# An eight-head graph attention layer: destination rows by gathers on POOL, or by loads of 128 nodes and a one-hot product inside a pipeline of four stages

## The chip, the cores and the metric

One core of one Trainium2 chip runs the whole program. The metric is the device time of one execution in microseconds (us). TensorE is called PE here (its loading of the stationary operand PEld), VectorE DVE, ScalarE ACT, GpSimd POOL and SyncE SP.

## What is computed

The graph has 3125 nodes with 256 features and 53125 edges sorted by destination. Seven layers run one after the other: an attention layer with 8 heads and edge features (layer 0), four layers that sum over edges (1 to 4) and two attention layers with 4 heads (5 and 6). The change concerns layer 0:

```python
h = (x @ W.T).reshape(n, 8, 32)
alpha = jnp.einsum('ehd,hd->eh', h[src], a_src) + jnp.einsum('ehd,hd->eh', h[dst], a_dst)
enc = jax.nn.relu(edge_attr @ edge_W.T + edge_b).reshape(-1, 8, 32)
alpha = alpha + jnp.sum(enc * h[dst], axis=-1)
alpha = jnp.where(alpha >= 0, alpha, 0.2 * alpha)
ex = jnp.exp(alpha - segment_max(alpha, dst)[dst])
out = segment_sum(h[src] * (ex / segment_sum(ex, dst)[dst])[..., None], dst) + bias
```

So each edge needs the row of its source (for its message) and the row of its destination (for the score, through a product with `enc`).

## The kernel before

Before each layer, `node_pe` and its partners make a table in DRAM: for each node its 256 transformed features and, in attention layers, its scores (272 floats in layer 0). The edges are cut into 416 tiles of 128, and 8 tiles make a group, so each layer is a loop over 52 groups. The engines run their own programs and meet at semaphores; each waits in the order in which its program is written.

In layer 0 (`edge_pe` L395, `edge_act` L705, `edge_dve` L824, and parts of the SP and POOL programs) one group goes like this. POOL gathers destination rows (`drows`, L1367, 8 gathers of 128 rows, in two halves that are freed by `drows_free`) and source rows (`rows`, L1377, 8 gathers, two buffers). PE multiplies 4 edge attributes by `w_edge` (`encode`, L470) into two PSUM buffers, DVE multiplies that by the destination rows (L919), sums within each head (L924) and adds the rest of the score (L927, L954), and takes the leaky maximum (L956, `al_ready`). Then comes the segment maximum: PE turns the scores (L482), DVE scans forward and backward (L964, L965), the tiles' ends are carried across (L972 to L980, L486, L487, L492), the maximum is formed and subtracted (L983 to L990, `shift_ready`), PE turns the result back (L495), ACT takes the exponential (L725, L727). DVE forms messages (L905, 8 operations), and PE sums them by destination with a one-hot matrix from ACT (L717, L721; `tile_sums`, L404, L408), 32 + 16 matrix products in the trace's count. DVE adds the sums of the group before into `acc` (L840, L842) after the next scores are ready.

Layers 5 and 6 (`gat_pe`, `gat_act`, `gat_dve`) have the same steps for 4 heads in another order: in step g the scores of group g+1 go through their maximum while the messages of group g are formed (L1057, two operations) and summed (L577), with four source buffers. The destination's scores there come by a one-hot product: SP loads the destination's rank within a tile (`high_row`), DVE compares it with the partition's number (L1012), PE multiplies (L541).

A float32 matrix product is two MATMUL records in the trace, so "x8" at L577 are four products.

## Time and profile before

| | us |
|---|---|
| median of 3 runs (5507.58 to 5520.36) | 5510.82 |
| the profiled execution, its own time | 5494.46 |
| its span, first to last instruction | 5492.4 |
| layer 0's loop, first to last addition of a group | 135.0 to 1162.6 |
| the rest of the span, layers 1 to 6 | 1162.6 to 5492.4 |

The page gives the busy time of each engine over the whole span. The groups by line give what one instruction takes. The timeline gives start, duration and, in brackets, the idle time before an instruction and what ended it. A name with q (SPq, DVEq) is the engine's sequencer.

### The profile page before, as it was taken

The page shows a single profiled execution, that of the slowest core. Times are in us where ns is not written, and L with a number is a line of the kernel's source. Part 1 is how long each engine was busy: PE and PEld are TensorE (multiplying, and loading weights), DVE is VectorE, ACT ScalarE, POOL GpSimd, SP SyncE. Part 2 cuts the span into 40 slices and gives each one's busy share as a digit, 9 for nine tenths or more (in the row PEclk, how much of TensorE's full clock was granted, in tenths as well). Part 3 has the DMA queues.
Part 4 walks back from the last instruction along what each step waited for, and adds up shares of the span by engine and source line. Part 5 has one row for each costly group of instructions (what it writes and reads, how often), then busy time and mean ns, then how long its engine had stood idle before and what let it go on. Part 6 is the DMA issues. An engine that isn't in the chain of part 4 may idle for free.

```text
span 5492.4 us, 66855 instructions
## 1 busy us (share of the span) xinstructions
PE 3655.0 (67%) x16350; PEld 2679.7 (49%) x16351; DVE 2261.1 (41%) x6651; ACT 1016.6 (19%) x2763; POOL 3362.7 (61%) x3409
## 2 busy tenths in 40 slices
PE   4878787776566656666666555665587776577764
PEld 3666666654444444444444334444355554455543
DVE  2666666653222222222222332222265555555554
ACT  2222212222000100001000110000243332333332
POOL 3777777721777467773777217774277772777740
PEclk8666666666777887778777767777687776777765
DMA  4433434411333233332333113332255551555520
GB/s 125 113 112 113 112 112 113 112 43 32 105 104 105 80 99 104 105 104 74 105 105 104 44 36 105 105 105 67 78 145 143 138 143 51 153 147 143 147 80 19
DMA packets 332933, 553.52 MB, mean 101 GB/s; under 512 B 175666, under 2 KB 211562, under 8 KB 332306
## 3 DMA queue, kind: packets, MB, share of 16 engines
q0 software_dynamic: 160384, 449.20, 28.8%
q1 hardware_dynamic: 172386, 102.66, 7.0%
q14 instruction: 123, 1.01, 0.1%
q8 instruction: 40, 0.66, 0.1%
HBM read 521.42 MB, written 30.20 MB: 100 GB/s over the span
## 4 chain that ended last, share of the span: by engine, by line
POOL 43%; issue 19%; PE 18%; DVE 12%; DMA 5%; ACT 2%; DVEq 2%; SPq 0%; POOLq 0%; ACTq 0%
POOL rows L1377 40%; PE ps L701 3%; POOL drows L1367 3%; PE ps L577 3%; PE ps L470 2%; PE ps L688 2%; DMA drows<-table,dst_idx 2%; DMA rows<-table,src_idx 2%; PE ps L666 2%; PE ps L672 2%; DVE rows L905 1%; PE ps L650 1%; PE ps L678 1%; DVE rows L1057 1%; DVE inv L1158 1%
## 5 line engine op out<-in xcount | busy, mean ns | idle before, releaser
L1377 POOL DMA_INDIRECT rows<-table,src_idx x2912 | 2944.2, 1011 | 1446.4 <-issue 872.2
L414 PE MATMUL ps<-rows,attr 128*128 128x256 f32 x3328 | 1175.0, 530 | 772.1 <-DMA rows<-table,src_idx 501.8
L414 PEld LDWEIGHTS ps<-rows,attr 128*128 128x128 f32 x3328 | 899.6, 277 | 1014.1 <-DVE attr L833 567.7
L842 DVE TENSOR_TENSOR acc<-acc,ps 128x256 f32 x260 | 108.6, 418 | 1513.6 <-PE ps L421 1513.6
L1367 POOL DMA_INDIRECT drows<-table,dst_idx x416 | 394.3, 948 | 209.4 <-issue 116.7
L775 ACT ACTIVATE rows<-ps 128x256 f32<-128x256 f32 x208 | 79.7, 383 | 2055.4 <-PE ps L414 2055.4
L833 DVE TENSOR_SCALAR attr<-iota,local 128x128 f32<-128x128 f32 x1664 | 353.8, 302 | 199.6 <-issue 184.0
L470 PE MATMUL ps<-w_edge,attr 4*128 4x256 f32 x832 | 304.1, 524 | 76.7 <-DVEq L923 69.1
L577 PE MATMUL ps<-rows,attr 128*128 128x260 f32 x832 | 313.4, 528 | 33.7 <-DVE rows L1057 33.7
L577 PE MATMUL ps<-rows,w_roots 128*128 128x260 f32 x832 | 312.6, 527 | 25.4 <-DVE rows L1057 25.1
L404 PE MATMUL ps<-rows 128*128 128x128 f32 x1664 | 307.8, 370 | 0.0
L404 PEld LDWEIGHTS ps<-rows 128*128 128x128 f32 x1664 | 297.9, 282 | 1.3
L470 PEld LDWEIGHTS ps<-w_edge,attr 4*128 4x128 f32 x832 | 204.2, 257 | 137.4 <-DVEq L923 78.5
L1057 DVE TENSOR_TENSOR rows<-rows 128x1024 f32<-128x1024 f32 x208 | 250.2, 1203 | 2.4 <-ACT rows L752 1.3
L577 PEld LDWEIGHTS ps<-rows,attr 128*128 128x128 f32 x832 | 201.0, 259 | 88.5 <-DVE rows L1057 40.0
L577 PEld LDWEIGHTS ps<-rows,w_roots 128*128 128x128 f32 x832 | 201.7, 260 | 81.3 <-DVE rows L1057 35.5
L701 PE MATMUL ps<-w_table,rows 128*128 128x256 f32 (+2 forms) x700 | 190.2, 435 | 60.6 <-DVE rows L1182 36.5
L717 ACT ACTIVATE rows<-iota,local 128x128 f32<-128x128 f32 x416 | 127.1, 387 | 486.1 <-DVEq L879 486.1
L701 PEld LDWEIGHTS ps<-w_table,rows 128*128 128x128 f32 x700 | 150.3, 219 | 92.7 <-DVE rows L1182 37.5
L666 PE MATMUL ps<-rows,mean_w 128*128 128x512 f32 (+1 forms) x160 | 87.9, 725 | 110.8 <-DVE rows L1185 44.0
L905 DVE TENSOR_TENSOR rows<-rows,ps 128x256 f32<-128x256 f32 x416 | 142.4, 415 | 46.4 <-ACT ps L727 46.4
L742 ACT ACTIVATE w_roots<-iota,local 128x128 f32<-128x128 f32 x416 | 127.2, 388 | 184.3 <-DVEq L1100 184.3
(213 smaller groups left out, 4158.2 us busy)
## 6 DMA issues: line engine op xcount, KB each, us to landing
drows<-in_tiles SPq DMA_DIRECT2D x104, 512.0 KB
rows<-table,src_idx POOLq DMA_INDIRECT x2912
table<-rows SPq DMA_DIRECT2D x20, 640.0 KB, 3.3
drows<-table,dst_idx POOLq DMA_INDIRECT x416, 2.8
table<-rows SPq DMA_DIRECT2D x10, 660.0 KB, 3.4
pens<-pen_rows SPq DMA_DIRECT2D x104, 48.1 KB
table<-rows SPq DMA_DIRECT2D x5, 680.0 KB, 3.4
gat_pen_row<-pen_ends SPq DMA_DIRECT2D x208, 0.1 KB
```

The costliest lines, as they stand in the source:

```text
L404: ins = mm(sum_ps[par % 2 if kind == "sum" else 0][f], lhs[:, f * P:(f + 1) * P], hot, start=k == 0, stop=k == T - 1)
L414: ins = mm(node_ps[par % 2], sum_hot[:, par % 2, k, :], src_rows(l, par)[:, k, 0:D], start=k == 0, stop=k == T - 1)
L470: ins = mm(enc_ps[q][:, j, :], attr[:, par, k * P:(k + 1) * P], w_edge[:, :], start=True, stop=True)
L577: ins = mm(gat_node_ps[par], gat_hot[par][:, k, :], src_rows(l, b)[:, k, 0:D + H], start=k == 0, stop=k == T - 1)
L666: ins = mm(wide(0)[:, lo:lo + n], mean_w[:, :], v[:, f, lo:lo + n], start=f == 0, stop=f == 1)
L701: ins = mm(ps[:, b, 0:w], x[:, f, k * P:(k + 1) * P], w_table[s + 1][:, f, 0:w], start=f == 0, stop=f == 1)
L742: ins = nc.scalar.activation(gat_hot[par][:, k, :], iota[:, 0:P], ACT.Abs, scale=-1.0, bias=local[:, bass.ds(g * T + k, 1)])
L833: return V.tensor_scalar(hot, iota[:, 0:P] if w is None else iota[:, bass.ds(w * P, P)], local[:, bass.ds(g * T + k, 1)], None, ALU.is_equal)
L905: V.tensor_tensor(msg[:, k, :].rearrange("p (h d) -> p h d", h=H), src_rows(l, par)[:, k, 0:D].rearrange("p (h d) -> p h d", h=H), ex_ps[p ...
L1057: V.tensor_tensor(x[:, :, 0:D].rearrange("p t (h d) -> p t h d", h=H), x[:, :, 0:D].rearrange("p t (h d) -> p t h d", h=H), x[:, :, D:D + ...
L1367: pool.indirect_dma_start(drows[:, k // 4, k % 4, :], None, tables[l][:, :], bass.IndirectOffsetOnAxis(ap=dst_idx[:, g * T + k:g * T + k + ...
L1377: pool.indirect_dma_start(src_rows(l, par)[:, k, :], None, tables[l][:, :], bass.IndirectOffsetOnAxis(ap=src_idx[:, g * T + k:g * T + k + ...
```

## The change

Layer 0 gets the form of layers 5 and 6. Source rows have four buffers. POOL no longer gathers destination rows: destinations are sorted, so all destinations of a tile lie within 128 consecutive nodes of the table, and SP loads these 128 rows for each tile (`spans`, one buffer per tile, 8 loads in a group, each with an address that SP reads from `tile_base`). DVE makes the one-hot matrix (`edge_turned`) from the ranks that SP loads (`high_row`), and PE multiplies it by `spans`, which gives the destination's row for each edge in PSUM (`h_ps`, two banks, one buffer for a pair of tiles). The attributes and `w_edge` are split into three bf16 parts each in the setup, so that `encode` becomes one bf16 product over 36 rows into `enc_ps` (one bank); ACT takes its positive part into SBUF (`encoded`), and DVE multiplies and sums per head (`products`). The penalties of the segment maximum come from the tables that layers 5 and 6 already use.

In step g the scores of group n = g+1 go through their maximum, the messages of group g are formed and summed, and the score products of group m = g+2 are made at the end of the step in four pairs of tiles: pairs 0 and 1, then the rescale factors of n and the turned sums of g, then pairs 2 and 3.

```diff
-ROW_BUFS = [2 if k[0] == "gat_edge" else SUM_BUFS for k in LAYERS]
+ROW_BUFS = [SUM_BUFS] * NL
...
+            def score_inputs(m, j, h, q):
+                par, turn = pair_of(j, h)
+                if q == 0:
+                    pe.wait_ge(attr_landed[par], 16 * (turn + 1))
+                if not (q == 0 and isinstance(m, int) and m == 0):
+                    pe.wait_ge(enc_copied, 4 * m + q)
+                for i in range(2):
+                    k = 2 * q + i
+                    ins = mm(enc_ps[:, i, :], attr[:, par, k * P:(k + 1) * P], w_enc[:, :], start=True, stop=True)
+                ins.then_inc(enc_ready, 1)
+                if q == 0:
+                    pe.wait_ge(edge_turned_ready, m + 1)
+                pe.wait_ge(span_landed[q], 32 * (m + 1))
+                if not (q == 0 and isinstance(m, int) and m == 0):
+                    pe.wait_ge(prod_ready, 4 * m + q)
+                for i in range(2):
+                    k = 2 * q + i
+                    ins = mm(ps[:, i, 0:TW], edge_turned[:, par, k, :], spans[:, k, :], start=True, stop=True)
+                ins.then_inc(h_ready, 1)
...
+            def step(g, h, j):
+                n = None if is_last(g) else g + 1
+                m = None if n is None or is_last(n) else n + 1
+                of_m = (m, *next_group(j, h, 2))
+                if n is not None:
+                    turn_scores(n)
+                sums(g, j, 0, range(0, 4))
+                if n is not None:
+                    edges(n)
+                sums(g, j, 1, range(4, 6))
+                if n is not None:
+                    carries(n)
+                sum_tiles(j % 2, j, range(6, 8)).then_inc(node_ready, 1)
+                if n is not None:
+                    turn_back(n)
+                if m is not None:
+                    score_inputs(*of_m, 0)
+                    score_inputs(*of_m, 1)
+                if n is not None:
+                    rescales(n)
+                turn_sums(g, j)
+                if m is not None:
+                    score_inputs(*of_m, 2)
+                    score_inputs(*of_m, 3)
...
+            def encoded(m, q):
+                at = 4 * m + q
+                act.wait_ge(enc_ready, at + 1)
+                if not (isinstance(at, int) and at < 2):
+                    act.wait_ge(prod_ready, at - 1)
+                nc.scalar.activation(enc[:, q % 2, :, :], enc_ps, ACT.Relu).then_inc(enc_copied, 1)
...
+            def products(m, q):
+                at = 4 * m + q
+                dve.wait_ge(enc_copied, at + 1)
+                dve.wait_ge(h_ready, at + 1)
+                V.tensor_copy(er[:, 2 * q:2 * q + 2, :], h_ps[:, :, D + 8:D + 16]).then_inc(er_copied, 1)
+                V.tensor_tensor(prod[:, q % 2, :, :], enc[:, q % 2, :, :], h_ps[:, :, 0:D], ALU.mult).then_inc(prod_ready, 1)
+                dve.wait_ge(prod_ready, at + 1)
+                V.tensor_reduce(grid(al)[:, 2 * q:2 * q + 2, :], prod[:, q % 2, :, :].rearrange("p t (h d) -> p t h d", h=H),
+                                AX.X, ALU.add).then_inc(reduced, 1)
+            def edge_scores(n, b, h):
+                dve.wait_ge(reduced, 4 * n + 4)
+                dve.wait_ge(er_copied, 4 * n + 4)
+                ch.then(V.tensor_tensor(grid(al), grid(al), er[:, :, :], ALU.add))
+                rows_landed(dve, l, b, h)
+                ch.then(V.tensor_tensor(grid(al), grid(al), src_rows(l, b)[:, :, D:D + H], ALU.add))
+                V.scalar_tensor_tensor(al3[:, 0:TH], al[:, 0:TH], 0.2, al[:, 0:TH], ALU.mult, ALU.max).then_inc(al_ready, 1)
...
+            def step(g, h, j):
+                n = None if is_last(g) else g + 1
+                m = None if n is None or is_last(n) else n + 1
+                of_n, of_x = next_group(j, h, 1), next_group(j, h, 3)
+                if n is not None:
+                    edge_scores(n, *of_n)
+                messages(g, j, 0)
+                if not (isinstance(g, int) and g == 0):
+                    add_group(g - 1, (j - 1) % 2)
+                if n is not None:
+                    scans(n, *of_n)
+                messages(g, j, 1)
+                if n is not None:
+                    carry(n, of_n[0] % 2)
+                rescale_node(g, j % 2)
+                if n is not None:
+                    maxima(n, of_n[0] % 2)
+                if m is not None:
+                    for q in range(4):
+                        products(m, q)
+                    if not is_last(m):
+                        turned_hots(m + 1, *of_x)
...
+            for k in range(PARTS):
+                for j in range(PARTS):
+                    at = 4 * (PARTS * k + j)
+                    sp.dma_start(attr_parts[at:at + 4, :].rearrange("c (b n) -> (c b) n", n=ATTR), attr_part[:, k, :]).then_inc(aside, 16)
+                sp.dma_start(w_edge_parts[k], w_edge_part[:, k, :]).then_inc(aside, 16)
+            sp.wait_ge(aside, ASIDE)
...
+            def edge_tables(x, h, par):
+                early = isinstance(x, int)
+                if not early:
+                    sp.wait_ge(edge_turned_ready, x - 1)
+                sp.dma_start(high_row[:, par, :], in_tiles[bass.ds(x, 1), :].partition_broadcast(P)).then_inc(high_landed[par], 16)
+                if not early:
+                    sp.wait_ge(enc_ready, 4 * x - 4)
+                sp.dma_start(attr[:, par, :], attr_parts[:, bass.ds(x * T * P, T * P)]).then_inc(attr_landed[par], 16)
+                for q in range(4):
+                    if not (early and x == 0):
+                        sp.wait_ge(h_ready, 4 * x + q - 3)
+                    for k in (2 * q, 2 * q + 1):
+                        node = sp.value_load(tile_base[0:1, bass.ds(x * T + k, 1)], min_val=0, max_val=NPAD - P)
+                        sp.dma_start(spans[:, k, :], tables[0][bass.ds(node, P), :]).then_inc(span_landed[q], 16)
+                sp.wait_ge(seg_free, x + 1)
+                sp.dma_start(pens[0:T * 8, par, :], pen_rows[bass.ds(x * T, T), :].unsqueeze(1).broadcast_to([T, 8, PENS])
+                             ).then_inc(seg_landed[par], 16)
+                for j in range(2):
+                    at = (2 * par + j) * 8 * SLOTS
+                    sp.dma_start(edge_pen_row[0:1, at:at + 8 * SLOTS].rearrange("o (h s) -> o h s", h=8)[:, :, 1 - j:SLOTS - j],
+                                 pen_ends[j:j + 1, bass.ds(x * T, T)].unsqueeze(1).broadcast_to([1, 8, T])
+                                 ).then_inc(seg_landed[par], 16)
...
-                    if kind == "gat_edge":
-                        for k in range(T):
-                            if k % 4 == 0 and g > 0:
-                                wait_alone(pool, drows_free, 2 * g - 1 + k // 4)
-                            pool.indirect_dma_start(
-                                drows[:, k // 4, k % 4, :], None, tables[l][:, :],
-                                bass.IndirectOffsetOnAxis(ap=dst_idx[:, g * T + k:g * T + k + 1], axis=0)
-                                ).then_inc(dst_landed[k // 4], 16)
...
+            for rest, part_of in ((attr_rest, attr_part), (w_edge_rest, w_edge_part)):
+                for k in range(PARTS):
+                    ch.then(V.tensor_copy(part_of[:, k, :], rest))
+                    if k < PARTS - 1:
+                        ch.then(V.tensor_tensor(rest, rest, part_of[:, k, :], ALU.subtract))
```

## Rows read from the trace of the kernel before

**Rows 1.** The page: the span, and the chain that ended last by line.
```profile
span 5492.4 us, 66855 instructions
...
POOL rows L1377 40%; PE ps L701 3%; POOL drows L1367 3%; PE ps L577 3%; PE ps L470 2%; PE ps L688 2%; DMA drows<-table,dst_idx 2%; DMA rows<-table,src_idx 2%; PE ps L666 2%; PE ps L672 2%; DVE rows L905 1%; PE ps L650 1%; PE ps L678 1%; DVE rows L1057 1%; DVE inv L1158 1%
```

**Rows 2.** Instructions of L842: count, min/median/max ns, first and last start.
```profile
L842 DVEq ALU_OP  x52: 40/40/45, 135.0 to 1162.6; - x52
```

**Rows 3.** Groups by form, 0 to 1100 us: busy us, mean ns | idle before, releasers.
```profile
L1377 POOL DMA_INDIRECT rows<-table,src_idx x398 | 388.0, 975 | 121.2 <-issue 119.7 <-DVEq L929 1.5
L1367 POOL DMA_INDIRECT drows<-table,dst_idx x400 | 378.9, 947 | 204.5 <-issue 111.8 <-DMA table<-rows 83.0 <-DVEq L929 9.7
...
L919 DVE SCALAR_TENSOR_TENSOR rows<-ps,drows 128x512 f32<-128x512 f32 x198 | 126.6, 678 | 64.3 <-DMA drows<-table,dst_idx 64.3
L924 DVE TENSOR_REDUCE al<-rows 128x16 f32<-128x512 f32 x198 | 125.0, 670 | 0.0
...
L721 ACT ACTIVATE rows<-rows,unit 128x1024 f32<-128x1024 f32 x49 | 56.3, 1148 | 1.6
```

**Rows 4.** Stretches: length, busy us (count) PE PEld DVE ACT POOL, PEclk, DMA share, GB/s.
```profile
400.00:600.00 200.00, 158.96 (x794) 128.57 (x792) 138.16 (x458) 42.24 (x137) 151.88 (x159) 0.67 0.40 112
4000.00:4500.00 500.00, 393.46 (x2671) 271.28 (x2670) 286.77 (x851) 193.54 (x595) 397.68 (x336) 0.77 0.54 142
602.00:603.00 1.00, 0.49 (x4) 0.20 (x2) 0.00 (x0) 1.00 (x5) 0.72 (x1) 0.50 0.43 139
605.00:606.00 1.00, 1.00 (x4) 0.81 (x3) 1.00 (x2) 0.00 (x0) 0.69 (x2) 0.50 0.29 91
4303.00:4304.00 1.00, 0.56 (x1) 0.50 (x2) 0.90 (x3) 0.00 (x0) 1.00 (x1) 0.50 0.94 300
4310.00:4311.00 1.00, 0.69 (x4) 0.25 (x2) 0.93 (x5) 0.27 (x1) 0.94 (x1) 1.00 0.48 131
```

**Rows 5.** Groups by form, 3950 to 5400 us (layers 5 and 6): busy us, mean ns | idle.
```profile
L1377 POOL DMA_INDIRECT rows<-table,src_idx x830 | 958.0, 1154 | 255.2 <-issue 240.7 <-DVEq L1101 14.5
```

**Rows 6.** Timeline of two steps of layer 5, at two clocks: start us, us, instruction.
```profile
4301.84 0.19 DVE L1019 TENSOR_TENSOR al<-ps,rows 128x32 f32<-128x32 f32 x1 [2.79 <-DMA rows<-table,src_idx]
...
4303.44 3.83 PE L577 MATMUL ps<-rows,attr 128*128 128x260 f32 x8 [0.67 <-DVE rows L1057]
...
4310.69 0.20 DVE L1049 TENSOR_SCALAR rescale<-ps,segmax 4x1 f32<-4x1 f32 x1
...
4312.97 0.19 DVE L1019 TENSOR_TENSOR al<-ps,rows 128x32 f32<-128x32 f32 x1 [1.42 <-DMA rows<-table,src_idx]
...
4314.58 2.02 PE L577 MATMUL ps<-rows,w_roots 128*128 128x260 f32 x8 [0.78 <-DVE rows L1057]
...
4318.60 1.14 PE L577 MATMUL ps<-rows,w_roots 128*128 128x260 f32 x4
...
4319.95 0.20 DVE L1049 TENSOR_SCALAR rescale<-ps,segmax 4x1 f32<-4x1 f32 x1
4320.08 0.73 DVE L1012 TENSOR_SCALAR attr<-drows,rank 128x1024 bf16<-128x1024 f32 x1
...
4321.56 0.60 PE L571 MATMUL ps<-rescale_e,head_of 4*128 4x1 f32 x4
...
4322.49 0.42 PE L591 MATMUL ps<-ident,w_roots 128*4 128x128 f32 x1
```

**Rows 7.** Timeline of one group of layer 0.
```profile
609.74 0.20 DVE L990 TENSOR_SCALAR rescale<-ps,segmax 8x1 f32<-8x1 f32 x1
...
610.09 0.34 PE L495 MATMUL ps<-ident,shifted 64*128 64x64 f32 x1 [1.44 <-DVE rescale L990]
...
619.47 0.22 DVE L954 TENSOR_TENSOR al<-al,rows 128x64 f32<-128x64 f32 x1 [0.23 <-DVE al L927]
619.84 0.22 DVE L956 SCALAR_TENSOR_TENSOR al<-al 128x64 f32<-128x64 f32 x1
```

**Rows 8.** The timeline of SP's sequencer in layer 5: two loads, one after the other.
```profile
4311.65 1.43 SPq L1284 DMA_DIRECT2D gat_pen_row<-pen_ends  x2
```

**Rows 9.** The page: issues, KB each, median us from issue to landing.
```profile
table<-rows SPq DMA_DIRECT2D x20, 640.0 KB, 3.3
```

**Rows 10.** Setup: DVE's timeline at 28 us.
```profile
28.78 1.88 DVE L1449 TENSOR_TENSOR rT<-rT 104x516 f32<-104x516 int32 x3
```

More of the change, by code:

```diff
@@ L190, in gnn_program @@
         resch_ps = ps[0:8, 5, 388:389]
-        ex_ps = [ps[:, 6 + p, 0:64] for p in range(2)]
         er_ps = ps[:, 4, 0:4 * T]
@@ new lines, in hot @@
+            def hot(g, par, half):
+                if half == 0:
+                    if isinstance(g, int) and g == 0:
+                        act.wait_ge(consts, CONSTS)
+                        act.wait_ge(aside, ASIDE)
+                    else:
+                        act.wait_ge(windows_done, g - 1)
+                for k in range(4 * half, 4 * half + 4):
+                    ins = nc.scalar.activation(edge_hot[par][:, k, :], iota[:, 0:P], ACT.Abs, scale=-1.0,
+                                               bias=local[:, bass.ds(g * T + k, 1)])
+                if half == 1:
+                    ins.then_inc(hot_step, 1)
+                    act.wait_ge(hot_step, g + 1)
+                    nc.scalar.activation(edge_hot[par], edge_hot[par], ACT.Relu, scale=-1.0, bias=unit[:, :]).then_inc(onehot_ready, 1)
@@ L734, in gat_act @@
+            hot(0, 0, 0)
+            hot(0, 0, 1)
+            for q in range(4):
+                encoded(0, q)
+            for q in range(3):
+                encoded(1, q)
+            weights(0, 0)
+            encoded(1, 3)
+            rescales(0, 0)
+            gat_loop(act, step)
         def gat_act(act, l):
@@ new lines, in maxima @@
+            def maxima(n, par):
+                dve.wait_ge(scans_ready, n + 1)
+                ch.then(V.tensor_tensor(segmax[0:TH, :], fwd[0:TH, :], bwd[0:TH, :], ALU.max))
+                dve.wait_ge(carryT_ready, n + 1)
+                for j in range(2):
+                    ch.then(V.scalar_tensor_tensor(segmax[0:TH, :], pens[0:TH, par, P + 1 + j * P:2 * P + 1 + j * P],
+                                                   carry_ps[0:TH, j:j + 1], segmax[0:TH, :], ALU.add, ALU.max))
+                V.tensor_tensor(shifted[0:TH, :], alT_ps[0:TH, :], segmax[0:TH, :], ALU.subtract)
+                V.tensor_scalar(rescale[0:H, :], carry_ps[0:H, 0:1], segmax[0:H, 0:1], 0.0, ALU.subtract,
+                                ALU.min).then_inc(shift_ready, 1)
+                dve.sem_inc(seg_free, 1)
@@ new lines, in edge_dve @@
+            ch.then(V.memset(edge_row[:, :], 0.0))
+            ch.then(V.memset(edge_row[0:1, 0:HS].rearrange("o (h s) -> o h s", h=H)[:, :, 0:1], -BIG))
+            ch.then(V.memset(edge_row[0:1, HS:2 * HS].rearrange("o (h s) -> o h s", h=H)[:, :, T:SLOTS], -BIG))
+            turned_hots(0, 0, 0)
+            for q in range(4):
+                products(0, q)
+            turned_hots(1, 1, 0)
+            edge_scores(0, 0, 0)
+            scans(0, 0, 0)
+            products(1, 0)
+            products(1, 1)
@@ new lines, in edge_dve, with sum_dve, make_onehot, add_window @@
+            carry(0, 0)
+            products(1, 2)
+            maxima(0, 0)
+            products(1, 3)
+            turned_hots(2, 2, 0)
+            ch.flat()
+            stepping(dve, ch, step, EDGE_STEPS)
+            add_group(NG - 1, 1)
+        def sum_dve(dve, l, turns, sum_turns):
+            V = nc.vector
+            node_reg = dve.alloc_register(f"node{l}")
+            def make_onehot(g, k, w, par):
+                return V.tensor_scalar(sum_hot[:, par % 2, k, :], iota[:, 0:P] if w is None else iota[:, bass.ds(w * P, P)],
+                                       local[:, bass.ds(g * T + k, 1)], None, ALU.is_equal)
+            def add_window(node, par):
+                win = acc[:, :, bass.ds(node, P)]
+                return V.tensor_tensor(win, win, sums_ps[par % 2], ALU.add)
+            def add_group(g, par):
@@ L994, in edge_dve, with hot_group, step @@
-            V.memset(edge_row[:, :], -BIG)
-            ch.then(V.memset(pen_row[:, :], -BIG))
-            group_loop(dve, step, per=CHAIN_STEPS[kind], chain=ch)
-            add_group(NG - 1)
+                dve.sem_inc(rows_free, 1)
+            def hot_group(g, par):
+                for k in range(T):
+                    make_onehot(g, k, None, par).then_inc(tile_ready, 1)
+            def step(g, h, par):
+                if not is_last(g):
+                    hot_group(g + 1, par + 1)
+                add_group(g, par)
```

632 lines of the change are left out of this document (302 added, 330 removed).

## The prediction

> **What bounds the kernel now.** I read the page first: 40% of the chain that ended last is POOL issuing gathers of source rows, 3% its gathers of destination rows [rows 1]. The change touches layer 0 alone, so the stage to look at is its loop. Its 52 additions of a group start between 135.0 and 1162.6 [rows 2]: (1162.6 - 135.0) / 51 = 20.15 us per step. The groups by form for that stretch show why. POOL issues 398 + 400 gathers, busy for 388.0 + 378.9 us and idle ahead of them for 121.2 + 204.5 us, of which 83.0 is the wait for the table at the start [rows 3]. That is (1092.6 - 83.0) / 798 = 1.265 us for each, and 16 in a step make 20.2 us. So POOL alone fills the step, and everything else (PE 0.79 busy, DVE 0.69 [rows 4]) runs beside it. That is the point to see: an edit that halves POOL's work uncovers whatever chain lies underneath, and the question is how long that chain is in its new order.
>
> **What is removed.** Eight of the 16 gathers go: POOL needs 8 x 1.265 = 10.1 us per step. In layers 5 and 6 a gather takes (958.0 + 255.2) / 830 = 1.46 us [rows 5], which would make it 11.7. Either way POOL, now with four buffers and free to run ahead, is no longer the bound unless a step falls under 12 us. The two-record float32 encode, the denominators' 16 records and the seven penalty operations on DVE go too; they were beside POOL's work or are replaced below.
>
> **The new step: one chain through DVE and PE.** The first part (scores of n, messages and addition, scans, carry, maximum) is what layers 5 and 6 do already, so their steps price it. From L1019 to the end of L1049 it takes 4320.15 - 4312.97 = 7.2 us when PE is at its full clock and 4310.89 - 4301.84 = 9.05 when the first four products run at half clock, 3.83 us against 2.02 [rows 6]. I add 0.8: one more dependent addition (destination scores), 0.37 us from start to start as between L954 and L956 [rows 7], 0.15 for the wider scores, and some 0.3 for a carry of 72 places instead of 36 (an estimate; between nothing and twice that). That gives 8.0 at full and 9.85 at half clock.
>
> Then come the score products, and here the order of PE's program matters. `score_inputs(m, 0)` stands behind `turn_back(n)`, which waits for `shift_ready`, DVE's last operation of the first part. So PE can make nothing of the products ahead of time, and `h_ps` has one buffer: pair q+1 waits for DVE's product of pair q. What is queued behind that wait is all of PE's later work: the next pair, the rescale factors of n and the turned sums of g, for which ACT and DVE's next addition wait. Per pair:
> PE turns back: 609.74 + 0.20 to 610.43, 0.5 us [rows 7], once.
> Encode, two bf16 products of 256 columns: not in the trace. It lies between nothing and the pair of float32 products of 260 columns at L577, 1.14 [rows 6]; I take 0.3 at full and 0.6 at half clock, nearer the low end because it is one pass of a single record where float32 has two records. Only pairs 0 and 2 show it: for 1 and 3 it runs while DVE multiplies.
> Destination rows, two float32 products of 272 columns: 1.14 at full [rows 6], half of 3.83 = 1.9 at half clock.
> DVE's copy of the scores and its product: L919 has the same 128x512 with one side in PSUM, 0.68 [rows 3], and with the small copy and the hop 0.85. Its sum (L924, 0.67) falls under PE's next pair, except for the last.
> ACT's positive part of 128x512: half of L721's 1.148 [rows 3], some 0.6, hidden by the 1.14 of the destination rows; without that cover it would cost 0.6 a pair.
> So pair 0 takes 0.5 + 0.3 + 1.14 + 0.85 = 2.8 (3.85 at half clock), each other pair 0.15 + 1.14 + 0.85 = 2.15 (2.9).
> Between pairs 1 and 2 PE makes the rescale factors and turns the sums: L571 to L591, 4321.56 to 4322.91 = 1.35 [rows 6], and the encode 0.3; 1.0 of it runs beside DVE's product, so 0.65 more. At half clock the 1.35 becomes 1.35 to 2.7; I take 2.0, and with encode 0.6 that is 1.6 more.
> At the end: the last sum 0.67 with its wait 0.15, and `edge_turned`, 128x1024 like L1012, 0.73 [rows 6]: 1.55.
>
> At full clock throughout: 8.0 + 2.8 + 2.15 + 0.65 + 4.3 + 1.55 = 19.45. First part at half, the rest at full: 9.85 + 11.45 = 21.3. First part at half, pairs 0 and 1 at full, the rest at half: 9.85 + 2.8 + 2.15 + 1.6 + 5.8 + 1.55 = 23.75. Half throughout: 25.55.
>
> **Which clock.** The granted clock averages 0.67 in layer 0 and 0.77 in layer 5 [rows 4], between the levels 1.2 and 2.4 GHz. In layer 5 it stands at half after PE has waited for rows and through the first four products, and is full by 4310 [rows 4]; a step of the new loop begins the same way, since PE waits from the last pair over 1.55 + 0.97 us of DVE work and then for a message. So I take 9.85 for the first part. In layer 0 the clock was at half at 602, with PE busy for half of the microsecond, and still at 605 with PE busy throughout [rows 4]: it falls where PE works in pieces with gaps, and dense work takes a while to raise it. The new pairs are such pieces, 1.14 of work in 2.15. So I take full for pairs 0 and 1, behind the dense sums, and half for 2 and 3, behind the small turned pieces: 23.75 us.
> The Trainium skill (TensorE: Matmul & The Clock Gate, A second HAM failure mode: psum-queue depth-cycling) says that short idles between groups of matmuls, as PSUM banks are cycled, can make the clock swing between its levels. Rows 4 at 602 agree with it for gaps that come from waits; by the rule the step is 23.75, without it 21.3.
>
> **SP, the transfers and the setup.** SP now issues 13 loads in a step, 0.7 us each by L1284 [rows 8], 9.1 us, and reads 8 addresses. A pair's `spans` are free again when its product is done and are needed a whole step later, so the 3.3 us that a transfer of 640 KB takes to land [rows 9] is hidden; without that cover it would be the price. Behind SP's wait for `h_ready` stand the other pairs' loads and the penalties, needed a step later too. Bytes per step: 1.11 MB gathered, 1.11 in spans, 0.5 ranks, 0.2 other: 2.9 MB in 23.75 us is 122 GB/s, and layers 5 and 6 move 142 [rows 4]. I cost both at nothing.
> Setup: five passes of DVE over 1664 columns; L1449 takes 1.88 for 1540 [rows 10], so 2.0 each and 10 us, ahead of everything that waits for DVE there (half of it if copies run faster). Then nine stores of 426 KB, up to 9 x 2.1 = 19 us at the rate of rows 9, mostly beside the first table's products. I take 12 us, from 5 to 25.
>
> **Sum.** 51 x (23.75 - 20.15) = 184, and 12, is 196 us on the profiled execution's 5494.5 (span 5492.4 [rows 1] and 2.1 around it): 5690. The median of the runs lies 16 us above that execution; I forecast 5695.
>
> **Rivals.**
> Clock full from the score pairs on: 21.3 a step, 51 x 1.15 + 12 = +71, 5565. For it: the sums ahead of the pairs are dense. Against: the turned pieces between pairs 1 and 2.
> Clock full throughout: 19.45, 51 x (-0.70) + 12 = -24, 5471, faster. This is the one that ends on the other side; it decides from a step under 19.9. It needs PE never to be idle long at the start of a step, against what layer 5 shows at 4303.
> The chain is hidden and POOL bounds: 11.7 a step, -431 + 12, 5075. This is the step that a pipeline of four stages suggests; against it stands that the product of pair 0 waits for `shift_ready`. The Trainium skill (SBUF — State Buffer, SBUF: two separate sides) says that DVE operations using both port pairs keep GpSimd from writing descriptors. Rows 5 beside rows 3 agree, 1.46 against 1.265; by that rule this rival's step is 11.7, not 10.1.
> SP bounds: if reading an address costs over 1.8 us, 9.1 + 8 x 1.8 passes 23.75; at 2.5 it is 29.1 and 5960. The trace has no such read.
> Half clock throughout: 25.55, 5782.
>
> **How the numbers follow.** About 0.2% (11 us) can be told from no change. Forecast (23 to 24.5 a step) 0.45; full from the pairs on 0.20; full throughout 0.15; a step near 19.9, so no change, 0.08; POOL bound 0.05; half throughout 0.04; SP bound 0.03. Faster 0.20, same 0.08, slower 0.72. The range takes in the forecast with its setup of 5 to 25 and its unknown encode and carry, the rival at 5565, no change and half throughout: 5490 to 5790. It leaves out the faster cases and SP.
>
> **What would show it.** In the changed kernel's trace: gathers with long idle times ahead of them, released by DVE; a step of 23 to 24.5 us in the loop's additions; PE idle ahead of the second to fourth pair until DVE's product; DVE idle ahead of each product until PE; a granted clock of half over pairs 2 and 3. Wrong, if pair 0 starts before `shift_ready`, if the clock stays full over the pairs, or if PE waits for `spans`.

## The result and the profile after

| | before | after |
|---|---|---|
| median, us | 5510.89 (8 runs, 5506.96 to 5520.36) | 5693.3 (8 runs, 5670.66 to 5707.44) |
| ratio | | 1.0328, 95% interval 1.0311 to 1.0345 |
| span of the profiled execution, us | 5492.4 | 5706.7 |

The change makes the kernel 182 us slower, and 5695 was forecast. That the total came within 2 us is partly luck: the step on the clock did not come out, and several errors in the sum cancelled. This is told below.

The two spans differ by 214.3 us. By the first gather of each layer, the setup has 13.3 of it (104.1 against 90.8), layer 0 174.3 (its first gather to that of layer 1: 1541.7 - 104.1 = 1437.6 against 1354.1 - 90.8 = 1263.3), layer 6 18.2 (828.8 against 810.6, the same code), layers 1 to 5 8.5. The profiled execution of after lies 15 us above its median, that of before 16 below its own, so the medians differ by less.

The page of after, for rows 1 and 9: span, the chain that ended last by engine and by line, two of its DMA issues.
```profile
span 5706.7 us, 66763 instructions
...
POOL 39%; PE 27%; issue 16%; DVE 11%; DMA 3%; ACT 1%; DVEq 1%; SPq 1%; POOLq 0%; ACTq 0%
POOL rows L1535 39%; PE ps L483 5%; PE ps L447 5%; PE ps L763 3%; DMA rows<-table,src_idx 2%; PE ps L750 2%; DVE norm L964 2%; PE ps L728 2%; PE ps L734 2%; PE ps L639 1%; DVE rows L1015 1%; PE ps L712 1%; PE ps L740 1%; PE ps L438 1%; PE ps L477 1%
...
rT<-table SPq DMA_DIRECT2D x416, 136.0 KB, 2.1
...
attr_parts<-acc SPq DMA_DIRECT2D x9, 416.0 KB
```
The destination gathers have left the chain; their rows now come by 416 loads of `spans` (the tile is named rT, in whose memory it lies). L1535 issues the gathers of all seven layers.

The additions of a group in after (count, min/median/max ns, first and last start), for rows 2:
```profile
L1032 DVEq ALU_OP  x52: 40/40/47, 171.6 to 1349.6; - x52
```
By these additions, which the forecast went by, a step is (1349.6 - 171.6) / 51 = 23.10 us, against 20.15 before. The last two intervals, 10.05 and 6.75 us, have no score products to make; without them a step is some 23.7.

The groups by form of after, 0 to 1400 us, for rows 3 (busy us, mean ns | idle before, releasers):
```profile
L1535 POOL DMA_INDIRECT rows<-table,src_idx x416 | 450.9, 1084 | 837.8 <-DVEq L1059 628.0 <-issue 113.5 <-DMA table<-rows 96.3
...
L447 PE MATMUL ps<-rT,attr 128*128 128x272 f32 x832 | 311.4, 508 | 68.8 <-DVE norm L964 66.9 <-DMA rT<-table 1.9
...
L966 DVE TENSOR_REDUCE al<-norm 128x16 f32<-128x512 f32 x208 | 142.7, 686 | 7.2
L964 DVE TENSOR_TENSOR norm<-rT,ps 128x512 f32<-128x512 f32 x208 | 140.9, 677 | 0.0
...
L963 DVE COPY er<-ps 128x16 f32<-128x16 f32 x208 | 36.4, 175 | 328.0 <-PE ps L447 328.0
```
POOL now waits 628 us for DVE to free buffers; in rows 3 its gathers waited for DVE 1.5 and 9.7 us. DVE waits 328 us ahead of the copies of the pairs, always for PE's destination rows (L447), and PE waits for `spans` 1.9 us in the whole layer.

One step of after by the timeline, for rows 6 and 7 (start us, us, instruction [idle before <-releaser]):
```profile
712.05 0.75 DVE L955 TENSOR_SCALAR attr<-high_rows,rank 128x1024 f32<-128x1024 f32 x1
714.87 0.23 DVE L973 TENSOR_TENSOR al<-al,er 128x64 f32<-128x64 f32 x1 [2.06 <-issue]
...
716.92 3.90 PE L483 MATMUL ps<-rows,rT 128*128 128x265 f32 x8 [0.65 <-DVE rows L1015]
...
718.94 2.15 POOL L1535 DMA_INDIRECT rows<-table,src_idx  x1 [13.64 <-DVEq L1059]
719.07 1.19 DVE L1015 TENSOR_TENSOR rows<-rows 128x1024 f32<-128x1024 f32 x1
...
721.39 0.94 POOL L1535 DMA_INDIRECT rows<-table,src_idx  x1 [0.30 <-issue]
...
722.05 2.14 PE L483 MATMUL ps<-rows,rT 128*128 128x265 f32 x4
...
725.79 0.20 DVE L1007 TENSOR_SCALAR rescale<-ps,segmax 8x1 f32<-8x1 f32 x1
...
726.69 0.37 PE L472 MATMUL ps<-ident,shifted 64*128 64x64 f32 x1
...
727.42 1.89 PE L447 MATMUL ps<-rT,attr 128*128 128x272 f32 x4
...
729.41 0.18 DVE L963 COPY er<-ps 128x16 f32<-128x16 f32 x1 [3.43 <-PE ps L447]
...
730.33 1.16 PE L447 MATMUL ps<-rT,attr 128*128 128x272 f32 x4 [0.70 <-DVE norm L964]
...
731.59 0.17 DVE L963 COPY er<-ps 128x16 f32<-128x16 f32 x1 [0.69 <-PE ps L447]
```
This is the chain that was forecast: pair 0's rows are made only behind L1007 and L472, and the pairs alternate, PE waiting 0.70 for DVE's product and DVE 0.69 for PE's rows. The sums (L483) run at half clock, 3.90 and 2.14; pair 0 behind them still takes 1.89, and pair 1 1.16, full clock. Three of its rows are used further down: the 2.06 us ahead of L973, and the gather of 2.15 beside L1015.

Pair 2 in a step of the other kind (same view):
```profile
658.18 2.18 PE L447 MATMUL ps<-rT,attr 128*128 128x272 f32 x4
660.46 0.17 DVE L963 COPY er<-ps 128x16 f32<-128x16 f32 x1 [3.06 <-PE ps L447]
```
Here the destination rows take 2.18 instead of 1.16.

Stretches of after, for rows 4 (length, busy us (count) PE PEld DVE ACT POOL, PEclk, DMA share, GB/s): the loop, then a first part and the pairs behind it, for either kind of step.
```profile
300.00:1300.00 1000.00, 749.27 (x2649) 432.61 (x2648) 546.18 (x1386) 290.23 (x799) 367.76 (x336) 0.69 0.44 124
641.00:651.00 10.00, 7.74 (x29) 4.63 (x29) 6.68 (x21) 4.04 (x11) 5.09 (x5) 0.70 0.44 140
651.00:666.00 15.00, 11.29 (x34) 6.19 (x34) 6.66 (x15) 3.08 (x9) 3.66 (x4) 0.59 0.40 111
715.50:727.00 11.50, 10.47 (x31) 6.12 (x32) 6.13 (x18) 3.80 (x10) 6.53 (x6) 0.50 0.36 111
727.00:738.00 11.00, 7.83 (x34) 4.41 (x32) 6.00 (x13) 3.08 (x10) 2.30 (x3) 0.91 0.47 122
```
The clock swings from part to part. In the first step the first part stands at 0.70 and the pairs at 0.59; in the second the first part is at half throughout, 0.50, and the pairs are nearly full, 0.91.

The parts of a step, as means over 50 steps of the timeline (the starts of L973 and of the four copies L963, the ends of L1007 and of the fourth sum L966); "full" and "half" are typical steps whose pairs run at that clock:

| part | forecast | mean | pairs full (31 steps) | pairs half (19 steps) |
|---|---|---|---|---|
| first part, L973 to the end of L1007 | 9.85 | 10.60 | 11.1 | 9.9 |
| to the copy of pair 0 | 1.95 | 2.22 | 2.1 | 1.9 |
| to that of pair 1 | 2.15 | 2.54 | 2.18 | 3.17 |
| to that of pair 2 | 4.5 | 3.32 | 2.56 | 4.54 |
| to that of pair 3 | 2.9 | 2.56 | 2.18 | 3.17 |
| to the end of the sums | 2.4 with the next | 1.49 | 1.49 | 1.49 |
| to the next L973 | | 1.00 | 0.58 | 0.58 |
| sum | 23.75 | 23.7 | 22.1 | 24.8 |

The forecast's terms are moved to these marks: pair 0's 2.8 ended behind the 0.85 of copy and product, and the end's 1.55 began there, so 2.8 - 0.85 = 1.95 and 1.55 + 0.85 = 2.4.

### The profile page after: what moved, and what is told of

Its sections match the earlier page's. It is cut to its first block, busy times and chain, and to the rows that moved or that the text cites. A ratio compares the mean times of both kernels' runs of the same rounds, so it can differ in the third digit from the quotient of the medians.

```text
span 5706.7 us, 66763 instructions
## 1 busy us (share of the span) xinstructions
PE 3767.0 (66%) x15466; PEld 2551.6 (45%) x15467; DVE 2222.6 (39%) x5990; ACT 1150.7 (20%) x3023; POOL 3036.8 (53%) x2993
## 4 chain that ended last, share of the span: by engine, by line
POOL 39%; PE 27%; issue 16%; DVE 11%; DMA 3%; ACT 1%; DVEq 1%; SPq 1%; POOLq 0%; ACTq 0%
POOL rows L1535 39%; PE ps L483 5%; PE ps L447 5%; PE ps L763 3%; DMA rows<-table,src_idx 2%; PE ps L750 2%; DVE norm L964 2%; PE ps L728 2%; PE ps L734 2%; PE ps L639 1%; DVE rows L1015 1%; PE ps L712 1%; PE ps L740 1%; PE ps L438 1%; PE ps L477 1%
## 5 line engine op out<-in xcount | busy, mean ns | idle before, releaser
L1535 POOL DMA_INDIRECT rows<-table,src_idx x2912 | 3012.4, 1034 | 2195.1 <-issue 860.2
L1115 DVE TENSOR_TENSOR acc<-acc,ps 128x256 f32 x208 | 87.8, 422 | 1521.8 <-PE ps L567 1521.8
L483 PE MATMUL ps<-rows,rT 128*128 128x265 f32 x832 | 369.2, 603 | 36.2 <-DVE rows L1015 36.2
L447 PE MATMUL ps<-rT,attr 128*128 128x272 f32 x832 | 311.4, 508 | 68.8 <-DVE norm L964 66.9
L483 PEld LDWEIGHTS ps<-rows,rT 128*128 128x128 f32 x832 | 228.9, 295 | 109.9 <-DVE rows L1015 43.3
L447 PEld LDWEIGHTS ps<-rT,attr 128*128 128x128 f32 x832 | 175.4, 234 | 154.4 <-issue 126.3
L779 ACT ACTIVATE rT<-iota,local 128x128 f32<-128x128 f32 x416 | 127.2, 388 | 344.2 <-DVEq L1058 344.2
L963 DVE COPY er<-ps 128x16 f32<-128x16 f32 x208 | 36.4, 175 | 328.0 <-PE ps L447 328.0
L792 ACT ACTIVATE rT<-ps 128x512 f32<-128x512 f32 x208 | 123.6, 594 | 180.2 <-PE ps L438 178.6
```

The source lines that it names most:

```text
L447: ins = mm(ps[:, i, 0:TW], edge_turned[:, par, k, :], spans[:, k, :], start=True, stop=True)
L483: ins = mm(edge_node_ps[par], edge_hot[par][:, k, :], src_rows(l, b)[:, k, 0:D + H + 1], start=k == 0, stop=k == T - 1)
L779: ins = nc.scalar.activation(edge_hot[par][:, k, :], iota[:, 0:P], ACT.Abs, scale=-1.0, bias=local[:, bass.ds(g * T + k, 1)])
L792: nc.scalar.activation(enc[:, q % 2, :, :], enc_ps, ACT.Relu).then_inc(enc_copied, 1)
L1535: pool.indirect_dma_start(src_rows(l, par)[:, k, :], None, tables[l][:, :], bass.IndirectOffsetOnAxis(ap=src_idx[:, g * T + k:g * T + k + ...
```

## Experiments

Steps below are means over the same stretch of the loop, from one start of the leaky maximum (behind L973 and L975 in after) to the next: 23.71 us in after, 20.25 in before. Every ratio is to runs of before on the same chip. The profiled execution of after lies 15 us above its median, so its steps are too long by some 0.3 us (15 over 50 steps, an estimate), and differences of that size show nothing.

**The clock: `fill`.**
```diff
+            def fill(j, count):
+                for _ in range(count):
+                    mm(ps[:, 7 - j % 2, 392:512], ident[:, :], iota[:, 0:120], start=True, stop=True)
...
+                if q % 2 == 1:
+                    fill(j, 2)
                 pe.wait_ge(span_landed[q], 32 * (m + 1))
...
                     turn_scores(n)
+                    fill(j, 2)
...
                     score_inputs(*of_m, 3)
+                    fill(j, 10)
```


> The changed kernel, with float32 products of 128x120 on PE whose results nobody reads, put where PE only waits: two ahead of the destination rows of pairs 1 and 3, ten after pair 3, two before the sums. Theory (the clock): in the changed kernel's trace a step whose clock is full throughout takes 20.3 us, one with the first part at half 22.1, one with the pairs at half 24.7 to 25.2, and the mean of 50 is 23.7, with some 0.5 of it for the turn of DVE's loop. With PE kept busy most steps should be of the first kind: 20.3 + 0.5 = 20.8, so 50 x 2.9 = 145 us less, 5550, a ratio to before of about 1.007. Rival (the waits alone make the step long, the clock follows them): no gain, or a loss by what the added products delay: 5690 to 5750, 1.033 to 1.043.

Measured: 5536.74 us, 1.0073 (1.0056 to 1.009), a step of 20.17. The loop's stretch in the same view as above:
```profile
300.00:1100.00 800.00, 696.14 (x3727) 475.84 (x3728) 511.62 (x1296) 279.58 (x749) 343.12 (x313) 0.95 0.50 143
```
Work that nobody needs takes 3.5 us off the step, as much as the change had lost. The granted clock rises from 0.69 to 0.95, 39 of 50 first parts take 7.9 to 8.4, and in 46 steps the pairs take 2.18, 2.56 and 2.18. So what the low clock costs in after is as large as its loss, and the clock falls with PE's gaps, since filling them raises it. A first part at full clock takes what the forecast had for it, 8.0. The 20.3 us that the expectation calls a step at full clock throughout were steps of after whose first part stood at 0.73 and 0.82.

**PE's order: `first`.** The edit of PE's step, then that of ACT's.
```diff
+                if m is not None:
+                    score_inputs(*of_m, 0)
                 if n is not None:
                     turn_scores(n)
...
-                    score_inputs(*of_m, 0)
                     score_inputs(*of_m, 1)
...
+                if m is not None:
+                    encoded(m, 0)
                 if n is not None:
                     hot(n, b % 2, 0)
```


> The changed kernel with one step of the order altered: the encode and destination rows of pair 0 stand at the start of the step in PE's program (ahead of turn_scores) and the positive part of pair 0 ahead of the one-hot in ACT's, instead of behind turn_back and weights. Theory (pair 0 is late only because of PE's order): the 1.9 to 2.3 us between the end of L1007 and the copy of pair 0 go to about 0.1, 50 x 1.9 = 95 us less: 5600, a ratio of 1.016. Rival (the 1.6 us of PE only move to the start of the step, where the scores wait behind them): within 20 us of the changed kernel, 1.029 to 1.036.

Measured: 5534.02, 1.0064 (1.0047 to 1.008), a step of 20.48. The timeline around the end of the maximum in one step (L1009 and L965 are L1007 and L963 of after):
```profile
1081.96 0.20 DVE L1009 TENSOR_SCALAR rescale<-ps,segmax 8x1 f32<-8x1 f32 x1
1082.09 0.15 DVE L965 COPY er<-ps 128x16 f32<-128x16 f32 x1
```
The copy follows without a wait: the 2.2 us are gone. The gain is larger than expected, 3.2 a step, since the first part too became shorter, 10.60 to 9.75 on the mean. The granted clock over it rose from 0.60 to 0.74, now that PE starts the step with work.

**The single buffer: `double`.**
```diff
-        h_ps = ps[:, 0:2, 0:TW]
+        h_ps = [ps[:, b, 0:2 * D].rearrange("p (t d) -> p t d", t=2) for b in range(2)]
...
-                    pe.wait_ge(prod_ready, 4 * m + q)
+                    pe.wait_ge(prod_ready, 4 * m + q - 1)
...
-                    ins = mm(ps[:, i, 0:TW], edge_turned[:, par, k, :], spans[:, k, :], start=True, stop=True)
+                    ins = mm(h_ps[q % 2][:, i, :], edge_turned[:, par, k, :], spans[:, k, 0:D], start=True, stop=True)
```


> The changed kernel with two buffers for the destination rows of a pair: the product is made over 256 columns of the table row instead of 272, so that a pair fits one PSUM bank, and the two banks are used in turn. Left out by that: the destination's part of the score (the copy to er is still made, of other columns of the same size). Theory (single buffer: each pair waits for the product before it): pairs 1 to 3 now take 2.18, 2.56 and 2.18 us at full clock and 3.17, 4.54 and 3.17 at half; with two buffers DVE sets them, 0.18 + 0.68 + 0.69 = 1.55 each, plus the rescale factors and turned sums that still stand between: about 2 us less per step at full clock and 4 at half, 50 x 2.5 = 125 us, 5570, a ratio of 1.01. Rival (the clock: shorter pairs leave PE idle for longer elsewhere and more steps run at half clock): less than 60 us gained, 1.022 or more.

Measured: 5547.19, 1.0093 (1.0076 to 1.011), a step of 20.62. The four copies of a step:
```profile
219.36 0.17 DVE L963 COPY er<-ps 128x16 f32<-128x16 f32 x1 [2.06 <-PE ps L447]
220.77 0.17 DVE L963 COPY er<-ps 128x16 f32<-128x16 f32 x1
223.26 0.17 DVE L963 COPY er<-ps 128x16 f32<-128x16 f32 x1 [1.01 <-PE ps L447]
224.67 0.17 DVE L963 COPY er<-ps 128x16 f32<-128x16 f32 x1
```
From copy to copy it is 1.41, 2.49 and 1.41 in every step but the first, so pairs 1 and 3 no longer wait and pair 2 waits only behind the rescale factors and turned sums. The first part stays at 10.63. The buffer was a cost of its own, as forecast: at full clock the three pairs take 5.31 instead of 6.92, 1.6 us less. The other half of the 3.1 us gained goes with the clock, as no step of `double` has its pairs at half, against 19 of 50 in after.

**POOL: `halfg`.**
```diff
-                    for k in range(T):
+                    for k in range(4 if l == 0 and g >= ROW_BUFS[0] else T):
                         pool.indirect_dma_start(
                             src_rows(l, par)[:, k, :], None, tables[l][:, :],
...
```


> The changed kernel, in layer 0 with 4 of the 8 source gathers of a group from the fifth group on (the other four tiles keep old rows, so half of the messages are left out). Theory (POOL has left the path): no change, 1.029 to 1.037 of before, because POOL's gathers already wait 12 to 14 us in a step for free buffers. Rival (the gathers still cost, by their transfers or by slowing DVE): each gather less saves up to 1.3 us, at most 5 us a step; even a tenth of that is 25 us, 1.028 or less.

Measured: 5671.94, 1.0318 (1.0297 to 1.0339), where after has 1.0328 (1.0311 to 1.0345). The step of its profiled execution is 23.19 against 23.71, but the executions of after themselves spread over 37 us, 0.7 a step. So half of the gathers are worth at most some 0.5 us a step, and perhaps nothing.

**One part of the change alone: `no_dst`** (the kernel before).
```diff
-                dve.wait_ge(dst_landed[hf], 64 * (g + 1))
+                dve.wait_ge(dst_landed[hf], 64)
...
-                    if kind == "gat_edge":
+                    if kind == "gat_edge" and g == 0:
...
```


> The kernel before with one part of the change alone: from the second group on the destination rows are not gathered (DVE multiplies by the rows of the first group, so the scores are of other data), and nothing else is touched. Theory (POOL's 16 gathers at 1.265 us fill the step of 20.15, PE and DVE run beside it): with 8 gathers the step falls to what PE needs, busy 0.79 of 20.15 = 16 us, or to POOL's 8 x 1.265 to 1.46 = 10.1 to 11.7 with two buffers' waits in between: 14 to 17 us, 51 x (-3 to -6) = -155 to -310 us, 5200 to 5350, a ratio of 0.945 to 0.972. Rival (a chain of the old order lies just under POOL's, so the gathers were never worth much): less than 1 us a step, 0.99 or more.

Measured: 5438.63, 0.9865 (0.9849 to 0.9882), a step of 18.85. Its gathers by form, 100 to 1100 us:
```profile
L1375 POOL DMA_INDIRECT rows<-table,src_idx x416 | 407.1, 979 | 554.4 <-DVEq L910 436.9 <-issue 117.4
```
The theory had 14 to 17 us. POOL waits 437 us for rows that DVE frees, so a chain of the old order lies 1.4 us under POOL's 20.25. The gathers did bound the kernel before, but in the old order taking half of them away could bring 1.4 us a step and no more.

**Both waits at once, and two buffers with nothing left out: `two_first`, `two`.** Both have this part:
```diff
+        edge_er_ps = [ps[:, 7 - b, 272:336].rearrange("p (t h) -> p t h", t=T) for b in range(2)]
...
+                    mm(edge_er_ps[par][:, k, :], edge_turned[:, par, k, :], spans[:, k, D + 8:D + 16], start=True, stop=True)
+                    ins = mm(h_ps[q % 2][:, i, :], edge_turned[:, par, k, :], spans[:, k, 0:D], start=True, stop=True)
```


> Both edits at once, with nothing left out: pair 0 at the start of the step as in the run before it, and two buffers for the destination rows, the destination's part of the score by a product of 8 columns per tile of its own into a bank that is free, from which DVE adds it (the four copies to er go). Theory (two separate waits of one chain): the savings add up. The run with pair 0 moved had a mean step of 20.44 us, the one with two buffers 20.61, the changed kernel 23.71; 20.44 + 20.61 - 23.71 = 17.3, and the added products of 8 columns cost PE up to 1 us of it: 17.3 to 18.5, 50 x (17.9 - 23.7) = -290 us, 5400, a ratio of 0.98. Rival (the two edits take away the same idle time, or PE becomes the bound): no better than the better of the two, 1.006.

> The changed kernel with two buffers for the destination rows and nothing left out: the destination's part of the score comes by a product of 8 columns per tile into a free bank, from which DVE adds it; the four copies to er go. Theory (the run with two buffers, 20.61 us a step, shows the wait for the single buffer): the same within 1 us, less 4 x 0.2 us of copies, plus up to 1 us of PE: 19.8 to 21, 1.000 to 1.014. Rival (that run gained because its copy or the left-out part was cheaper): near the changed kernel, 1.03.

Measured: `two_first` 5609.09, 1.0186 (1.0162 to 1.021), a step of 22.04; `two` 5712.87, 1.0362 (1.0341 to 1.0383), 24.45. Both expectations failed: the added products cost more than the 1 us allowed for. In `two` one pair at full clock:
```profile
722.46 0.39 PE L448 MATMUL ps<-rT,attr 128*128 128x8 f32 x2
...
722.71 0.68 PE L449 MATMUL ps<-rT,attr 128*128 128x256 f32 x2
...
723.22 0.28 PE L448 MATMUL ps<-rT,attr 128*128 128x8 f32 x2
...
723.36 0.68 PE L449 MATMUL ps<-rT,attr 128*128 128x256 f32 x2
```
Its groups by form, 0 to 1400 us:
```profile
L448 PEld LDWEIGHTS ps<-rT,attr 128*128 128x128 f32 x832 | 183.1, 243 | 82.3 <-issue 60.2
L448 PE MATMUL ps<-rT,attr 128*128 128x8 f32 x832 | 169.4, 277 | 1.5 <-DMA rT<-table 1.4
```
Every one of the 832 records loads a 128x128 stationary operand, whatever its columns. From 722.46 to 724.04 the pair takes 1.58 where 272 columns in one product take 1.16. From DVE's product of one pair to the next that makes 1.83, 2.96 and 1.83 at full clock, 1.3 us a step more than `double`. The rest of the 3.8 us between the two goes with the clock: in 25 of 50 steps of `two`, and 28 of `two_first`, the last two pairs are at half, in `double` in none, and the loop's granted clock is 0.69 in `two` against 0.79. Why the clock falls more often there was not traced, and whether the two savings add up with a cheaper way to the scores was not tried.

**The place of the products: `inter`.** The order of PE's step, then that of DVE's (ACT's positive parts move along; the lines that only ask for m or n are left out).
```diff
+                    score_inputs(*of_m, 0)
                     turn_scores(n)
                 sums(g, j, 0, range(0, 4))
                     edges(n)
+                    score_inputs(*of_m, 1)
                 sums(g, j, 1, range(4, 6))
                     carries(n)
+                    score_inputs(*of_m, 2)
                 sum_tiles(j % 2, j, range(6, 8)).then_inc(node_ready, 1)
                     turn_back(n)
+                    score_inputs(*of_m, 3)
                     rescales(n)
...
                 messages(g, j, 1)
+                    products(m, 0)
                     carry(n, of_n[0] % 2)
+                    products(m, 1)
                 rescale_node(g, j % 2)
                     maxima(n, of_n[0] % 2)
-                    for q in range(4):
-                        products(m, q)
+                    products(m, 2)
+                    products(m, 3)
```


> The changed kernel with its score products spread over the step instead of at its end: PE makes pair 0 at the start, pair 1 behind the tiles' ends (edges), pair 2 behind the carries, pair 3 behind turn_back; DVE multiplies pair 0 ahead of the carry, pair 1 behind it, pairs 2 and 3 behind the maxima. Theory (place): 1.9 to 2.3 us that DVE waits for the tiles' ends and the 2 us ahead of pair 0 take up a product of 1.55 each, and pairs 2 and 3 find their rows made: 23.7 - 1.9 - 2 x 1.55 = 18.7 or less, 50 x 5 = 250 us less, 5440, 0.987. Rival (each product that stands ahead of the carry holds up the scans' chain by 1.55, so the work only changes its place): 20.4 as with pair 0 alone moved, 1.006.

Measured: 5306.79, 0.9628 (0.9612 to 0.9644), a step of 15.66: faster than both kernels, with the same instructions. Its groups by form, 0 to 1000 us, and its stretch of the loop:
```profile
L966 DVE COPY er<-ps 128x16 f32<-128x16 f32 x208 | 34.7, 167 | 75.0 <-PE ps L447 70.6 <-issue 2.6 <-ACT rT L794 1.7
```
```profile
300.00:900.00 600.00, 507.21 (x2379) 319.07 (x2378) 483.02 (x1251) 254.63 (x718) 332.12 (x304) 0.91 0.66 185
```
DVE's wait for destination rows falls from 328 to 71 us. PE and DVE are busy for 0.85 and 0.81 of the time (0.75 and 0.55 in after), and the clock stands at 0.91 with no filling. `fill` takes 20.17 at 0.95, so some 4.5 of the 8 us come from the place of the products and not from the clock.

**The turn of DVE's loop, and filling once more: `inter_loop8`, `inter_fill`.** The first writes DVE's loop of layer 0 out for eight steps; the second adds `fill` of four products behind `turn_sums`.
```diff
-            with eng.Fori(0, NG // SUM_BUFS - 2) as i:
+            with dve.Fori(0, (NG - 3 * SUM_BUFS) // twice) as i:
```


> The kernel with the score products spread over the step (mean step 15.66 us, ratio 0.9628), and DVE's loop in layer 0 written out for eight steps instead of four, so that it turns 5 times instead of 11. Theory (a turn of DVE's loop costs the 2 to 2.4 us that DVE stands still there, and about 1 more as the clock falls behind it: steps of 17.0 to 18.2 against 14.5): 6 x 3 = 18 us less, 5289, 0.9595. Rival (other engines turn at the same place and cost the same time): no change, 0.962 to 0.9635.

> The kernel with the score products spread over the step, and four float32 products of 128x120 that nobody reads at the end of PE's step. Theory (PE's work is dense enough there, granted clock 0.91 in the loop, so little is left to gain): within 25 us, 0.958 to 0.965. Rival (the clock still costs as in the changed kernel): steps of 17 and more vanish, 50 x 1 = 50 us less, 0.954.

Measured: `inter_loop8` 5259.66, 0.9539 (0.9523 to 0.9555), a step of 15.19, the best here; `inter_fill` 5293.16, 0.9602 (0.9583 to 0.9622), 15.44. Layer 0 became 24.6 us shorter by the turns left out (1034.4 to 1009.8 from its first gather to that of layer 1). The other 18.7 between those two traces lie in layers that are the same. With dense work there is little for the filling to gain.

**The kernel before, again: `before_again`.**

> The kernel before, once more. In the traces of the changed kernel and of its four variants so far layer 6, whose code is the same, takes 823 to 829 us from its first gather to the end, in the trace of before 810.6, with a mean step of 11.8 instead of 11.5. Theory (the loops of layer 6 fall into one of several patterns of the clock by chance): this run shows 823 to 829 too, or another value. Rival (the change moves something that layer 6 feels): 810 again.

Measured: 5503.6; layer 6 takes 5501.7 - 4694.2 = 807.5. That speaks for the rival, but layer 6 takes 814.9 in `no_dst`, which has the code of before there, and 813.9 and 816.7 in `two` and `two_first`, so it isn't settled.

## Why the forecast came out, and which step failed

- **POOL leaves the path**: right (`halfg`, and 628 us of POOL waiting). What that could be worth in the old order was not worked out: `no_dst` puts it at 1.4 us a step.
- **One chain, set by PE's order and the single buffer**: right, shown by `first` and `double`. The prices of the pairs at each clock held: 2.15 and 2.9 forecast, 2.18 and 3.17 measured; 2.8 and 4.5 against 2.56 and 4.54 for pair 2. The encode, taken at 0.3 and 0.6, takes 0.39 and 0.63.
- **Which clock**: this is the step that failed. The forecast had "full for pairs 0 and 1, behind the dense sums, and half for 2 and 3". In 31 of 50 steps pairs 1 to 3 ran at full clock, which the prediction itself named as a sign of being wrong. In the other 19 the clock fell one pair earlier than forecast: at 651.52 pair 0 takes 1.18, at 653.72 pair 1 takes 2.09, and pairs 2 and 3 are at half. It never fell between pairs 1 and 2. That took 1.5 us off the terms of pairs 2 and 3 on the mean (7.4 forecast, 5.88 measured). All 28 steps whose first part is at half throughout have their pairs at full clock.
- **The first part** was too small in the other direction: 9.85 had only the first four products at half clock, but in 28 of 50 steps the whole of it was at half and took about 11.1. Its mean is 0.75 above the forecast; pairs 0 and 1 add 0.66, and the loop's turn, which was in no term, 0.43 (2.1 us in 10 of the 50 steps, as ahead of L973 at 714.87). 0.75 + 0.66 + 0.43 against 1.5 and 0.3 less at the end: hence 23.7 for 23.75. Two kinds of step, of 24.9 us with the pairs at half and 23.0 with them full (turns counted in), happen to average at the forecast: that is luck.
- **The sum**: 51 full steps were counted, 184 us, but the last two intervals are short, and the additions show 51 x (23.10 - 20.15) = 150. Not in the sum is the filling of the longer pipeline: from the first gather to the first addition it takes 171.6 - 104.1 = 67.5 us against 135.0 - 90.8 = 44.2, 23.3 more. Together, with 0.6 behind the last addition, they make the 174.3 of layer 0. The 26.7 us of layers 1 to 6 in these two executions were in no term. Last, 5690 and the 16 us of the median make 5706, and 5695 was written without a reason for the 11 us between; with 5706 the miss is 13.
- **Rivals**: full clock from the pairs on (21.3) describes 31 of the steps, at 22.1 because of the longer first part. Full throughout (19.45) can be had, as half of the steps of `fill`, 18.8 to 19.4, show, but not with the change alone; no step of after is like that. SP: eight loads with their address reads take 8.92 us (the timeline's row of L1434 at 704.64), 1.1 each, so SP does not bound the step.
- **Setup**: 12 forecast, 13.3 measured. Bf16 copies take 1.02 and subtractions 1.89 each, so the five passes take 3 x 1.02 + 2 x 1.89 = 6.8 on DVE. With the parts of `w_edge` and other small operations, and a start 1.9 us later, DVE reaches the same operation at 44.70 (L1627) where before had it at 32.50 (L1464). So 12.2 of the 13.3 are there before any store is waited for: the passes took less than the 10 forecast, other operations the rest, and the stores cost about 1.
- The Trainium skill's section on psum-queue depth-cycling (TensorE: Matmul & The Clock Gate) speaks of short idles between groups of products that make the clock swing. `fill` agrees: 0.69 to 0.95 with the gaps filled. The trace does not bear out that the swing lies between pairs 1 and 2, which the prediction made of it.

## What to carry to other kernels

When an engine's work is cut, first find the chain that lies under it: here, in the old order, it lay 1.4 us under a step of 20, and what replaced the gathers cost more than that. Work that alternates between two engines over one buffer at the end of a step costs the sum of both; the same instructions, spread into the waits of the chain that is there anyway, took 8 us less a step. Where PE waits in many short pieces, price the whole step at both clocks, and expect steps of both kinds rather than one clock for each piece; a run with the waits filled shows what the clock costs.

## What was not expected

- **Useless products made the kernel faster**, by 2.5% (1.0328 to 1.0073).
- **A turn of DVE's loop costs some 2 us** of standing still where DVE bounds: 2.06 ahead of L973, in which nothing else is waited for. Eight steps per turn instead of four saved 24.6 us in layer 0 of `inter`, 4.1 for each of the 6 turns left out, so a turn costs more than the standing still; the expectation put the rest down to the clock behind it, which no run separates.
- **One gather per group is long**, 2.15 us against 0.94, and it runs beside DVE's message product (L1015, 1.19 us, both from SBUF). The excess is 1.2. The Trainium skill (SBUF — State Buffer, SBUF: two separate sides) says that some DVE operations keep GpSimd from writing descriptors, and these rows agree. The trace bears it out: of the 375 gathers between 200 and 1300 us 46 are long, 2.10 on the mean, and they are just those that run beside this product; the other 329 take 0.95. In `halfg`, with half as many gathers, there are again 46. In layers 5 and 6 of before the 214 gathers that run beside a message product (L1057) for over 0.3 us take 1.59 on the mean, and the 492 that touch none 1.01. In layer 0 the long gather is also the first behind POOL's wait, but 213 of those 214 start without a wait of over 1 us, so it is not the wait. The 1.46 of rows 5 thus comes mostly from one gather in four that falls beside DVE's product, not from gathers that are all slower.
- **The same code takes 4135 to 4167 us** in layers 1 to 6, from the first gather of layer 1 to the end, in `two` and `inter` (4138.3 in before, 4165.0 in after). An eighth of the difference of the two profiled executions comes from there, and what sets it stays open.
